# Three matmuls of constants ahead of each filling step of two softmax attentions

## The edit

In both softmax attentions, PE issues three matmuls ahead of each of the six parts of the steps k = -3, -2 and -1. They multiply two bf16 constants (the identity and a mask, repeated to 512 columns), write one bank of PSUM that nothing reads before it is written anew, wait for no semaphore and signal none.

```diff
+        def keep_busy():
+
+            for n in range(3):
+                pe.matmul(c.S[:, 1, 1], c.ident_b[:], c.mask_q[:].unsqueeze(1).broadcast_to((P, G, P)),
+                          start=True, stop=True, skip_group_check=True)
+
         fold()
         for k in range(self.first, self.last + 1):
             for j in range(6):
+                if k < 0:
+                    keep_busy()
                 s, n = self.pass1_of(k, j)
                 if self.live(s):
                     pass1(s, n)
```

## The computation

```python
# x: (16, 256, 128); per-block weights; ln = layer norm without affine
x = ln(x + softmax_attention_rope(x))     # layer 0: q, k, v projections, rope, causal softmax, wo
x = ln(x + top2_of_8_experts_relu(x))     # hidden 512
x = ln(x + latent_attention_rope(x))      # layer 1: k, v from a normed latent of 32; causal softmax
x = ln(x + channel_mix(x))
x = ln(x + causal_sigmoid_attention(x))
x = ln(x + top2_of_8_experts_relu(x))     # hidden 256
x = ln(x + linear_attention(x))
x = ln(x + mlp(x))

def softmax_attention(x):                 # both layers, in outline
    q, k, v = heads(x)
    q, k = rope(q), rope(k)
    scores = einsum('bnqh,bnkh->bnqk', q, k) / sqrt(8)
    scores = where(causal, scores, -inf)
    ctx = einsum('bnqk,bnkh->bnqh', softmax(scores, axis=-1), v)
    return ctx.reshape(b, l, 128) @ wo
```

## Where the time went without the edit

| | before |
|---|---|
| time, median of 3 | 1574.0 us (1571.16 to 1581.67) |
| profiled execution | 1582.82 us, span 1581.0 us |
| PE busy | 1301.0 us (82%), 11776 matmuls |
| DVE, ACT, POOL busy | 949.9, 748.0, 598.4 us |
| chain that ended last | PE 66%, DVE 12%, POOL 8%, issue 8%, ACT 4% |
| mean granted TensorE clock | 0.874 |

### One profiled run, no edit

One profiled execution on the slowest core, in us unless ns is written; L12 is line 12 of the kernel. 1 busy time (PEld: TensorE's weight loads), 2 busy tenths in 40 slices (PEclk: granted clock), 3 DMA queues, 4 the chain that ended last, 5 costly groups with the idle time before them and its releaser, 6 DMA issues.

```text
span 1581.0 us, 32355 instructions
## 1 busy us (share of the span) xinstructions
PE 1301.0 (82%) x11776; PEld 1035.0 (65%) x11776; DVE 949.9 (60%) x2545; ACT 748.0 (47%) x1338; POOL 598.4 (38%) x945
## 2 busy tenths in 40 slices
PE   4899999894199279999998656888868999998887
PEld 3666666672199257777775444656538999996577
DVE  3577777734377466887786493232225666665856
ACT  1356566523144136666555343576644555553332
POOL 0144444423633754455554342565540110102423
PEclk9699999955599568999999795797868999998989
DMA  8200000000122300000000000000000000000001
GB/s 270 79 1 2 1 1 2 1 1 12 62 68 65 96 16 2 1 2 1 2 2 2 1 1 1 1 2 1 2 1 1 1 2 2 1 2 1 1 21 34
DMA packets 32684, 30.24 MB, mean 19 GB/s; under 512 B 4672, under 2 KB 29328, under 8 KB 31888
## 3 DMA queue, kind: packets, MB, share of 16 engines
q1 hardware_dynamic: 30480, 23.98, 4.9%
q0 software_dynamic: 2048, 4.20, 0.9%
HBM read 17.95 MB, written 10.22 MB: 18 GB/s over the span
## 4 chain that ended last, share of the span: by engine, by line
PE 66%; DVE 12%; POOL 8%; issue 8%; ACT 4%; DMA 1%; SPq 0%; POOLq 0%; DVEq 0%; ACTq 0%
PE O L1657 8%; PE S L378 7%; PE A L332 4%; PE O L442 4%; PE O L890 3%; PE O L2135 3%; PE S L1639 2%; PE A L354 2%; PE A L355 2%; PE S L871 2%; PE S L1641 2%; PE S L1640 2%; PE S L368 2%; PE O L446 2%; POOL rstd L177 2%
## 5 line engine op out<-in xcount | busy, mean ns | idle before, releaser
L237 POOL TENSOR_SCALAR_AFFINE_SELECT probs<-probs 128x512 f32<-128x512 f32 (+1 forms) x192 | 151.1, 787 | 381.7 <-ACT probs L583 381.7
L583 ACT ACTIVATE probs<-S 128x1024 f32<-128x1024 f32 x192 | 196.8, 1025 | 164.4 <-PE S L378 164.2
L693 DVE TENSOR_REDUCE nm<-S 128x4 f32<-128x1024 f32 x128 | 156.3, 1221 | 69.6 <-PE S L378 68.2
L1725 ACT ACTIVATE probs<-S,eb 128x256 f32<-128x256 f32 x256 | 107.6, 473 | 117.5 <-PE S L1641 117.5
L173 POOL TENSOR_TENSOR ve<-mv,eps 128x2 f32<-128x2 f32 x112 | 22.0, 197 | 355.4 <-DVE mv L165 355.4
L1657 PE MATMUL O<-ew,probs 128*128 128x128 f32 x1024 | 137.8, 277 | 0.3 <-ACT probs L1725 0.2
L1657 PEld LDWEIGHTS O<-ew,probs 128*128 128x128 f32 x1024 | 125.0, 191 | 5.2 <-ACT probs L1725 3.5
L949 ACT ACTIVATE probs<-S 128x1024 f32<-128x1024 f32 x96 | 94.5, 1023 | 44.6 <-PE S L871 44.3
L811 POOL TENSOR_SCALAR_AFFINE_SELECT probs<-probs 128x512 f32<-128x512 f32 (+1 forms) x96 | 74.9, 789 | 103.7 <-ACT probs L949 103.7
L378 PEld LDWEIGHTS S<-KS,QS 32*128 32x128 f32 x1024 | 75.1, 193 | 57.9 <-issue 57.9
L378 PE MATMUL S<-KS,QS 32*128 32x256 f32 (+1 forms) x1024 | 111.7, 317 | 0.0
(11 more groups left out here) (380 smaller groups left out, 3392.1 us busy)
## 6 DMA issues: line engine op xcount, KB each, us to landing
ew<-in_w SPq DMA_DIRECT2D x2, 2048.0 KB
moe_rows<-zeros SPq DMA_DIRECT2D x1, 2944.0 KB, 11.7
probs<-moe_rows SPq DMA_DIRECT2D x23, 128.0 KB, 2.5
ew<-in_w SPq DMA_DIRECT2D x2, 1024.0 KB
out<-X SPq DMA_DIRECT2D x16, 128.0 KB, 1.8
moe_made<-ctx_sb SPq DMA_DIRECT2D x12, 128.0 KB, 1.8
moe_made<-ctxT SPq DMA_DIRECT2D x11, 128.0 KB, 1.8
probs<-in_spread SPq DMA_DIRECT2D x1, 1024.0 KB, 5.0
```

The costliest lines, as they stand in the source:

```text
L237: pool.affine_select(block, block, [[0, heads], [1, P]], ALU.is_ge, 0.0, base=0, channel_multiplier=-1)\
L583: act.activation(c.probs[:, n].rearrange("p b g l -> p b (g l)"), c.S[:, 1], ACT.Exp, scale=self.scale)\
L693: dve.tensor_reduce(c.nm[:, 1, 2 * pr:2 * pr + 2, 2 * u:2 * u + 2], c.S[:, 0].rearrange("p b (g k) -> p b g k", g=2), AX.X, ALU.max, negat ...
L1725: act.activation(w["h"][:, x % 2, j], c.S[:, x % 2, bank, col:col + L], ACT.Relu, bias=w["b1"][:, x * self.NJ + j:x * self.NJ + j + 1]).th ...
```

## A guess before measuring

The first attention's filling was taken as a wait chain through PE, the second's as paced by POOL to 558 us. Minus 9 plus 8 in the first and about 0 in the second gave 1573 us, range 1566 to 1581.

## Timing with the edit

New time over old: 0.9939, so faster.

| | before | after |
|---|---|---|
| time, median (20 runs each) | 1574.37 us (1559.57 to 1581.67) | 1566.66 us (1551.87 to 1576.07) |
| ratio | | 0.9939, 95% interval 0.9915 to 0.9963 |
| profiled execution | 1582.82 us, span 1581.0 | 1555.75 us, span 1553.7 |
| PE busy | 1301.0 us | 1288.3 us |
| mean granted clock | 0.874 | 0.9 |

The kernel became 0.6% faster: about 8 us by the medians, 6 to 13 us by the interval.

What follows compares the result with a forecast made beforehand.

Steps and rivals of the forecast that it cites:

- The failed step: Savings from the higher TensorE clock in the filling steps: 8 to 10 us in the first attention, some 4 in the second.
- a saving of 9 us: First attention's filling chain: higher clock saves about 5 us on projections, nearly 4 on spread lines, about 1.5 on other matmuls.
- a price of 8: First attention: added matmuls cost 5 us ahead of the first transposes and 3 us among the 39 left.
- a saving of 4: Second attention, behind the POOL-paced part: two projection groups and a few spreads on the chain save some 4 us.
- a price of 3 to 4: Second attention, behind the POOL-paced part: added matmuls cost 3 to 4 us.
- nothing behind the filling steps: Behind the filling steps nothing keeps PE busy, so later stretches at the lower clock level stay.
- fifteen leading matmuls: First attention, between fold and first transposes: 3.2 us at the higher level, 6.4 at the lower; taken as 5 us.
- the 3 forecast: First attention, 39 matmuls behind the lead: about half fall into waits for ACT and DVE; the rest add 3 us.
- the share that was already fast: First attention: part of the window already ran fast (clock 0.66), so the saving was counted as 8 to 10 us.
- about 0: Second (latent) attention's net effect: some 4 us saved against 3 to 4 added.
- The part of its filling that POOL paces: Second attention to 558 us: POOL, busy 16.37 of 20 us with experts' norms, sets the pace; matmuls fill PE's idle time.

## Afterwards

### Why the prediction missed the gain

**The main cause.** The kernel became faster (ratio 0.9939, interval 0.9915 to 0.9963) because the added matmuls occupy the array, and TensorE then runs at its higher level for more of the filling steps of the two softmax attentions. Shown by taking away the occupation alone: with the same 54 matmuls per attention in the same places, but 16 columns wide and not 512, the ratio was 1.004 (1.0009 to 1.0071), and the first eight projection matmuls took 3.75 us; with the full width they took 1.99 us. It shows in whole executions too: the mean granted clock was 0.893 over the 20 of the changed kernel, 0.8775 over 35 of the kernel before, and 0.8735 over 12 with the narrow matmuls.

**The failed step: the saving was put too small.** The prediction named the clock as the gain and the exposed part of the added matmuls as the price, which was right. Its sum was a saving of 9 us less a price of 8 in the first attention, a saving of 4 less a price of 3 to 4 in the latent one, and nothing behind the filling steps: 1 us in favour. Measured were 1566.66 us against 1574.37, about 8 us. The prices were right, as the next two paragraphs show. By the traces of before and after the savings were 11 and 6 us, not 9 and 4, and the stretch behind the latent filling steps, put at nothing, gave 1.6 us. The trace of before is of a slow execution (1582.82 us): against the fastest untouched filling steps on record the savings are 8.5 and 3.8 us, so how much of the miss lies in which attention is not settled.

**The first attention: the price right, the saving 11 us for 9 by one trace.** From the fold (the small matmuls on weights that open an attention) to the first pass 2 it took 41.66 us before and 38.00 after. The fifteen leading matmuls held the first transposes back by 4.7 us, where 5 was forecast. The 39 others occupy 8.4 us at 0.216 each; PE's idle time fell by 5.5 us (9.87 to 4.35), so 7.6 of these 13.1 us were exposed (estimate), where 8 was forecast, 2.9 of them behind the lead for the 3 forecast. PE's other work then became 11.3 us shorter. But the untouched code took 38.88 us in the run where only the latent attention was changed; there the projections of the third sequence happened to be fast, and against that execution the saving is 8.5 us and the net gain 0.9 us, just what was forecast. The narrow matmuls left 42.35 us, near the trace of before. The prediction took the share that was already fast from one trace, as if it were fixed.

**The latent attention: about 0 was wrong.** The part of its filling that POOL paces kept its length, 43.76 us before and 43.57 after, as predicted. The part behind it went from 28.24 to 25.15 us, with the granted clock at 0.93 for 0.65. Of the added matmuls 21 stand there, 4.5 us at 0.216 each; PE's idle time fell by 1.5 us, so 3.1 us were exposed (estimate), where 3 to 4 was forecast. PE's other work became 6.2 us shorter, where 4 was forecast, although the projections of the third sequence still began at the lower level (two matmuls in 1.06 us, before and after; those of the second sequence went from 1.06 to 0.59). Part of that is chance: in the run where only the first attention was changed, this untouched part took 25.96 us, and against it the saving is 3.8 us. But from the fold to the first output transposes both executions with three full matmuls in each place of the latent attention (92.9 and 93.2 us) were faster than all three with none or with narrow ones (97.8, 95.5 and 97.9). By these executions the latent attention gained 2.3 to 5.0 us.

**Behind the filling steps: nothing was forecast.** From its first pass 2 to its first output transposes the latent attention took 24.19 us in both of these executions, and 25.77 to 25.82 in the three others: 1.6 us. How firm that is stays open, for with the leading matmuls left out it took 25.65. In the first attention this stretch shows no order: untouched it took 26.41 us in one execution and 22.55 in another, with the change 24.18.

**The lead.** It costs about what it brings. Leaving out the matmuls ahead of the first transposes, 15 and 6 of them, gave a ratio of 0.9952 (0.9919 to 0.9985), which can't be told from 0.9939.

**The dose.** Six matmuls in each place, not three, kept the mean clock at 0.893 and took 1578.42 us, 12 us more than three. The first attention's way from its fold to its first pass 2 grew by 7.0 us, to 44.97, in which PE was busy for 44.06.

**What stays open.** How the gain divides in time. With the change in the first attention alone the ratio was 0.9984 (0.9952 to 1.0016), in the latent one alone 0.998 (0.9944 to 1.0015): neither is clear of 1. The mean granted clock rose in both (0.884 and 0.886, for 0.8775), by about half of the whole rise each, though the record shows 1.00 at the start of every execution and so hides a part of the first attention's. Up to the first output transposes, the traces of changed and untouched filling steps differ by anything from a loss of 1.6 us to a gain of 10.8 us for the two attentions together, by which executions are set against each other. And why the kernel with the narrow matmuls has a lower clock than before, and is 0.4% slower, was not located.

**The two profiled spans mislead.** They differ by 27 us (1581.0 and 1553.7), over three times the measured gain: the one of before is slower than all 20 timed executions, the one of after the third fastest of 20. Half of the difference lies in the sigmoid attention, which the change does not touch: 200.8 against 187.2 us, at a granted clock of 0.79 against 0.87. In six other runs that stretch took 191.8 to 200.9 us in no order by their edits.

### What to carry to other kernels

Where a pipeline fills and PE waits between short pieces, matmuls of constants into a free bank can pay by keeping TensorE at its higher level for longer, if most of them fall into waits; three of 512 columns a part gave 0.6% here, and six lost it all again (ratio 1.0037). A block of them ahead of the first real work was paid in full (4.7 us), and leaving it out lost nothing that these runs show. Price such a change by what it saves as well as by what it costs: here the price was foreseen well, the saving was not. Judge such a change by many executions, their mean granted clock and its own stretches, and set them against more than one execution of the unchanged code.

### What was not expected of the hardware

The level of TensorE in the same code differs from one execution to the next. The untouched first attention took 68.07 and 61.43 us from its fold to its first output transposes in two executions, the untouched sigmoid stretch between 187.2 and 200.9 us over eight. The page "TensorE: Matmul & The Clock Gate" of the Trainium skill (Part 1) says that the number of slow matmuls at a kernel's start varies between runs of one kernel, and puts the penalty of this ramp at under 1% of a typical span. The traces agree that the moment varies: fifteen leading matmuls took 4.90 us in one execution and 5.98 in another. Here the level also changes again and again through whole stages, which no figure for a start covers: two executions of the changed kernel with mean granted clocks of 0.887 and 0.903 took 1573.74 and 1551.87 us, 1.4% apart.

Within one kernel the granted clock goes with most of the spread: over the 35 executions of the kernel before that were timed together, a clock higher by 0.01 goes with a time shorter by 10.5 us (correlation -0.86).

The record of the granted clock shows 1.00 for at least the first 24 us of each trace, also where the matmuls last as at the lower level (3.78 us at 19.33 us before, for a group that takes 1.99 at the higher). The length of like matmuls is the surer sign.
